# Rotary attentions of a fused eight-stage kernel: where the row of ones and the value tile are prepared

## The edit

The tile of ones is cut from 3 x 16 x 256 to 3 x 256 values. VectorE fills it ahead of the bias sum at the stage's start, and not between the first batch's rotations and the following statistics. SyncE sends it to the three k stacks, with the row repeated for the 16 heads by the access pattern, ahead of its first step, and not ahead of the first batch's largest scores. GpSimd fills the value tile before its first step, and not after the first batch's last subtraction.

```diff
-        ones = sb("ones_rows", [3, HEADS, SEQ], BF16)
+        ones = sb("ones_rows", [3, SEQ], BF16)
...
                         else:
-                            if step[1] == 0 and n == 0:
-                                sp.wait_ge(ones_made, 1)
-                                for b in range(STACKS):
-                                    sp.dma_start(stack[b][1][ROWS:ROWS + 3, :, :], ones[:, :, :]).then_inc(ones_loaded, 16)
                             max_rows(n, step[1])
 
+                sp.wait_ge(ones_made, 1)
+                row = ones[:, :].rearrange("p (o t) -> p o t", o=1).to_broadcast([3, HEADS, SEQ])
+                for b in range(STACKS):
+                    sp.dma_start(stack[b][1][ROWS:ROWS + 3, :, :], row).then_inc(ones_loaded, 16)
                 program()
...
-                            if kind == "k" and n == 0:
-                                dve.memset(ones[:, :, :], 1.0).then_inc(ones_made, 1)
...
                 norms.pre_carried(dve, 2)
+                dve.memset(ones[:, :], 1.0).then_inc(ones_made, 1)
                 dve.wait_ge(bias_full, 1)
...
-                            if step[1] == 2 and n == 0:
-                                clear_values()
...
                 norms.xn_carried(pool, 2)
+                clear_values()
                 program()
```

## The program it belongs to

```python
def _L2_attn_ref(x, Wq, bq, Wk, bk, Wv, bv, Wo, bo):
    H, HD = 16, 8
    q, k, v = (proj(Wq, bq), proj(Wk, bk), proj(Wv, bv))
    q = q * cos + rotate_half(q) * sin
    k = k * cos + rotate_half(k) * sin
    attn = jnp.einsum('bhqd,bhkd->bhqk', q, k) / jnp.sqrt(HD)
    attn = jax.nn.softmax(attn, axis=-1)
    out = jnp.einsum('bhqk,bhkd->bhqd', attn, v)
    return out.transpose(0, 2, 1, 3).reshape(b, t, d) @ Wo.T + bo
...
x = x + _layernorm(_L2_attn_ref(_layernorm(x, axis=-1), ...), axis=-1)
```

## Baseline

| | before |
|---|---|
| time, median of 3 runs | 2353.12 us (2346.35 to 2354.05) |
| the profiled execution: time, span | 2352.59 us, 2350.6 us |
| TensorE, VectorE, ScalarE, GpSimd busy, share of the span | 92%, 59%, 47%, 30% |
| mean granted clock of TensorE | 0.959 |
| first work of the stage L2a | at 1101 us |
| first product with the ones (L1110) in L2a | at 1143.19 us |
| the same in L3a | at 1774.69 us |

### Profiler output for the unedited kernel

How to read it: one execution, slowest core, us unless ns; L and a number is a source line. 1 busy time by engine, 2 the same in 40 slices (tenths; PEclk the granted TensorE clock), 3 DMA queues, 4 the chain that set the end, 5 groups by cost and what they waited for, 6 DMA issues and landing times. The chain is left out here.

```text
span 2350.6 us, 47803 instructions
## 1 busy us (share of the span) xinstructions
PE 2151.4 (92%) x18404; PEld 1291.1 (55%) x18404; DVE 1391.1 (59%) x3738; ACT 1094.6 (47%) x1779; POOL 707.6 (30%) x1411
## 2 busy tenths in 40 slices
PE   6786999999997999997899969999969999899998
PEld 4533777777775444443566644444436666444443
DVE  6964566666665555553788856777648888212111
ACT  3432455455553444442477753333316777433332
POOL 2233233333332001001567630010135775201000
PEclk9997999999998999998799989999978999999999
DMA  2001000000000000001433300000023333000000
GB/s 64 1 8 51 3 3 3 3 3 3 3 3 16 1 0 1 0 0 50 117 103 100 110 27 0 1 1 1 1 83 111 101 103 94 2 5 9 5 9 9
DMA packets 55765, 70.94 MB, mean 30 GB/s; under 512 B 8258, under 2 KB 43394, under 8 KB 55010
## 3 DMA queue, kind: packets, MB, share of 16 engines
q1 hardware_dynamic: 54708, 66.68, 9.7%
q0 software_dynamic: 832, 1.21, 0.2%
HBM read 52.88 MB, written 14.68 MB: 29 GB/s over the span
## 5 line engine op out<-in xcount | busy, mean ns | idle before, releaser
L1294 DVE TENSOR_REDUCE L3a_neg_max<-L3a_R 128x4 f32<-128x1024 f32 x128 | 154.7, 1220 | 32.1 <-PE L3a_R L1098 31.5
L1294 DVE TENSOR_REDUCE L2a_neg_max<-L2a_R 128x4 f32<-128x1024 f32 x128 | 154.7, 1220 | 31.6 <-PE L2a_R L1098 31.0
L379 PE MATMUL L1f_Y<-L1f_hidden,ffn_weights 128*128 128x512 f32 x320 | 162.8, 598 | 1.1 <-ACT L1f_cwT L599 1.1
L503 DVE TENSOR_TENSOR L1f_hidden<-L1f_C,L1f_activated 128x512 f32<-128x512 f32 x128 | 88.5, 692 | 119.4 <-ACT L1f_activated L445 118.5
L445 ACT ACTIVATE L2f_activated<-L2f_G,zero 128x512 f32<-128x512 f32 (+1 forms) x104 | 71.4, 687 | 188.1 <-PE L2f_C L370 172.6
L1185 ACT ACTIVATE L2a_expT<-L2a_R,zero 128x1024 f32<-128x1024 f32 x128 | 140.0, 1112 | 36.2 <-PE L2a_R L1110 36.2
L1185 ACT ACTIVATE L3a_expT<-L3a_R,zero 128x1024 f32<-128x1024 f32 x128 | 140.0, 1112 | 34.7 <-PE L3a_R L1110 34.5
L445 ACT ACTIVATE L1f_activated<-L1f_G,ffn_weights 128x512 f32<-128x512 f32 x128 | 88.0, 687 | 145.4 <-PE L1f_C L370 145.1
L495 DVE SCALAR_TENSOR_TENSOR L3f_hidden<-L3f_U,ffn_weights,L3f_activated 128x512 f32<-128x512 f32 x32 | 23.8, 746 | 214.6 <-ACT L3f_activated L445 214.4
L363 PE MATMUL L1f_G<-L1f_xnT,ffn_weights 128*128 128x512 f32 x280 | 143.1, 596 | 0.0
L1516 PE MATMUL L1a_G<-L1a_3R_R_and_4z_u,L1a_R_and_u 64*64 64x72 f32 x3072 | 123.1, 226 | 19.2 <-DVE L1a_3R_R_and_4z_u L1761 18.8
(11 more groups left out here) (483 smaller groups left out, 4880.9 us busy)
## 6 DMA issues: line engine op xcount, KB each, us to landing
L2a_q_stack<-L2a_scratch SPq DMA_DIRECT2D x32, 288.0 KB
L2a_k_stack<-L2a_scratch SPq DMA_DIRECT2D x96, 96.0 KB
L3a_q_stack<-L3a_scratch SPq DMA_DIRECT2D x32, 288.0 KB
L3a_k_stack<-L3a_scratch SPq DMA_DIRECT2D x96, 96.0 KB
L2a_scratch<-L2a_parts SPq DMA_DIRECT2D x32, 192.0 KB, 3.4
L3a_scratch<-L3a_parts SPq DMA_DIRECT2D x32, 192.0 KB, 3.3
ffn_weights<-in_L1f_w SPq DMA_DIRECT2D x2, 1024.0 KB, 6.7
ffn_weights<-in_L3f_h SPq DMA_DIRECT2D x2, 1024.0 KB, 7.2
```

Source lines behind the costliest of these rows:

```text
L379: ins = pe.matmul(Y[:, :], w, hid[0:items[k].rows, items[k].buffer, :], start=j == 0, stop=j == len(down) - 1 and not more)
L503: ins = dve.tensor_tensor(out, C[b][0:it.rows, :], a, ALU.mult)
L1294: dve.tensor_reduce(nmax[:, n % 2, c // 4, c % 2, at:at + 4], src, AX.X, ALU.max, negate=True)\
```

## Measured

The edit hardly moved the run time (-0.41%).

The changed kernel took 2340.29 us, median of 6 runs (2337.77 to 2343.11); the kernel before, run beside it, 2348.32 us (6 runs, 2346.35 to 2354.05). The ratio is 0.9959, 95% interval 0.9946 to 0.9971: faster by 0.41%, between 0.29% and 0.54%.

The account below looks back on a forecast made before the run. No engine is full at a rotary stage's start; the first batch's chain bounds it, with TensorE waiting. 3.4 + 2.2 = 5.6 us per stage, 11.2 us for two, four fifths counted: 9 us, giving 2344 us, between 2336 and 2351.

Parts of the forecast that it names:

- The fill on VectorE: Ahead of a rotary stage's first statistics: without this 3.47 us fill, the first batch's store and load come about 3.4 us earlier.
- "No collision" of the store: First batch's store in a rotary stage: it falls at about 1112 us, where the next stage's weight transfers have just ended.
- SyncE's 2.2 us: Before the store of the largest scores: issuing the ones takes 2.21 us; moved in front, it gains 2.2 us per stage.
- The value fill: GpSimd's 1.81 us fill leaves the third batch's normalisation path and fits a 1.92 us wait, at worst delaying an addition some tenths.
- Four fifths of the sum: Both rotary stages: of 11.2 us, four fifths, 9 us, remain after losses where the pipeline fills.
- The other side: Lower TensorE clock for longer in each stage, or earlier stores colliding with weights, loses more: about 2361 us; slower, chance 0.06.

## Review

### Why the prediction was right in amount, and which of its terms were not

**The main cause.** The kernel became faster, by 0.41% (0.29% to 0.54%), because VectorE no longer spends over 4 us on filling ones in the middle of the first batch's chain in each rotary stage: from that batch's last rotation to the next statistics took 4.7 us before and 0.4 us after. With VectorE's fill cut and moved alone, the kernel took 0.9967 of the time before (interval 0.9955 to 0.9979); with everything but that, 0.9996 (0.9983 to 1.0008). Cutting the tile to 256 columns without moving anything gave 0.9961 (0.9946 to 0.9976), moving the full fill without cutting it 0.9966 (0.9948 to 0.9983): either is enough, because the fill has to be short, or to stand where VectorE waits for the stage's first products.

**The predicted time.** 2344 us, between 2336 and 2351, was forecast from 2353.12 us, 9 us less; measured were 2340.29 us against 2348.32 us, 8.0 us between the medians, 9.6 us by the ratio. The traces give 7.3 us from the first rotary stage on. Direction and amount were right, and the main cause was the one named first; that the sum came out is in part luck, since a term that was too small, one that hardly showed, and an allowance for a loss that didn't occur made up for one another, as follows.

**The fill on VectorE: right, and larger than said.** The prediction took 3.4 us for it, from the 3.47 us of its record. The first batch's first store, the next transfer of the chain, came 4.4 us (L2a) and 4.2 us (L3a) earlier. The step that was mis-sized is reading the cost off the busy time alone: the 0.79 us in which VectorE sat idle ahead of the long fill belonged to it, 3.47 + 0.79 = 4.26 us, and vanished when the fill was cut at its old place. The Trainium skill agrees, in "VectorE: DVE Perf Modes", section "Zero memsets can be issued as uint32 (trn2)": a fill takes one cycle per element whatever the type. With the 0.96 GHz that the same page gives, an estimate by it is 4.27 us for 4096 columns and 0.27 us for 256; this case's traces show 4.26 us with the idle time, and 0.27 us.

**"No collision" of the store: wrong.** The prediction let the first batch's store fall after the weights' transfers, which in the profile before had ended. The earlier store met a busy queue: from its command to that of the load behind it took 4.8 and 5.1 us, for 3.6 before. The weights alone don't do it: with the ones sent at their old place and everything else as changed, it took 3.6 us in both stages. Nor do the ones alone: with the old long fill they were sent later, were through when the store came, and it took 3.6 us again. The change put three commands into the queue, behind the weights and ahead of the very store that it brought forward; since weights alone and ones that were through cost nothing, the delay is put down to ones that weren't through when it came. The Trainium skill has a rule that bears on this, in "DMA: Bandwidth & Descriptors", section "Queues, rings and completion order": on each DMA engine descriptors are consumed in ring order. This case's runs fit it, by those 1.1 and 1.5 us.

**SyncE's 2.2 us: the wait was there, the gain hardly.** The prediction added the 2.2 us that SyncE takes to issue the ones ahead of the store of the largest scores. There they did stand, and that store came 1.7 and 1.0 us earlier than with them put back. But the first product with the ones gained only 0.7 and 0.9 us, since VectorE's reductions ended its wait next (1.17 us in the changed kernel), and at the stage's last exponential nothing is seen: 280.3 and 280.5 us with the commands first, 280.1 and 280.9 us with them put back. The time was 0.9959 of before, and 0.9962 with them put back; a gain of up to about 3 us in the whole kernel could hide in these intervals. The step that failed is adding 2.2 us to 3.4 us: two waits in a chain add up only if nothing else stands right behind the second one. Besides, sending first is what held up the first load by 1.1 and 1.5 us.

**The value fill: harmless, and no gain.** It was said to fit into GpSimd's wait of 1.92 us, and did, at 0.1 us in L2a and nothing in L3a. That it also leaves the path to the third batch's normalisation brought nothing that shows; TensorE then idles 4.46 and 5.34 us for the first stacks anyway. With the fill put back the kernel took 0.9969 of before (0.9956 to 0.9982), and its one trace was even 1.7 and 1.2 us ahead at the last exponential, which is left open.

**Four fifths of the sum.** The prediction cut 5.6 us in a stage to 4.5, for losses where the pipeline fills; the stages gained 3.8 and 3.4 us at the last exponential. With VectorE's fill alone cut and moved, 4.4 and 4.1 us were gained at the first store, 3.6 and 3.6 us at the first scores, and 4.0 and 3.7 us at the last exponential: the filling of the pipeline took little. What was missing from the 5.6 us is SyncE's term.

**The other side** (2361 us, by a lower clock or a collision) didn't come; the collision was real, but it held up only the first load of a stage, by 1.1 and 1.5 us, of which nothing is seen at the last exponential.

### What to carry to other kernels

At the start of a stage a chain of single steps sets the time, and a one-time preparation that stands between two of its links costs its full length, here 4.3 us where the record has 3.47; look there first for one that can be cut (fill one row and repeat it by the access pattern of the transfer) or put into a wait. A microsecond gained at the front of such a chain came through nearly whole, 270 us later; one gained at a wait with the next limit right behind it came through in part at the next step, and wasn't seen at the end. And what is sent ahead of the work lies ahead of it in the queue: transfers sent early should be through before the first store that somebody waits for.

### What the runs showed that was not expected

- The idle time ahead of an operation can be part of the operation. The long fill is recorded with 3.47 us for 4096 columns, and at both places where it stood it started late by 0.8 us for no reason that the profile shows (0.79 us after the last rotation; at the stage's start 1.08 us after the first product, where the short one starts at 0.28 us). The short one is recorded with 0.27 us and no such gap.
- The same code in two stages, or two kernels that do the same, differed by up to 2.1 us at the last exponential. In the changed kernel and the one with the value fill put back, the granted clock of a TensorE that was busy throughout rose from 0.50 to 1.00 at different points of the same work, and that made 1.2 us ahead of L2a's first product with the values. Differences of that size in one trace were not read as an effect.
- The part of the kernel ahead of the change, the same in all eight, ended between 1095.07 and 1101.12 us. That spread of 6 us is nearly what the change gains, so its parts are better read within the stage than from one span.
